# Reordering the first stage of a graph, expert and slicing kernel: load order, where the slicing-weight products stand, and which engine forms one low part

## The chip, the cores and the metric

The kernel runs on the 8 cores of one Trainium2 chip. Each core takes 16 of the 128 graphs and works alone, without communication. The time is the device time in microseconds of the slowest core; lower is better.

Each core has a matrix engine (TensorE, in the rows PE, its weight loads PEld), a vector engine (VectorE, DVE), an activation engine (ScalarE, ACT), a general engine (GpSimd, POOL) and a queue that issues the loads and stores (SyncE, SP). Each runs its own instructions in the order in which they were written; semaphores tie them together.

## The reference

Four residual layers over x of shape (128 graphs, 64 nodes, 128 features):

```python
x = x + gnn0(layernorm(x), adj)       # graph attention, softmax over masked scores, ELU
x = x + experts(layernorm(x))         # a shared expert and 8 routed ones, top 2
x = x + gnn1(layernorm(x), adj)       # graph attention, leaky ReLU, GELU
x = x + slicing(layernorm(x))         # slice attention with a state-space scan inside
```

The part that matters here is the first half. The expert layer is

```python
shared = gelu(x @ W1s + b1s) @ W2s + b2s
rw = softmax(x @ Wr); topw, topi = top_k(rw, 2); topw = topw / sum(topw)
mask = sum(one_hot(topi) * topw)
h = gelu(einsum('bsd,edf->bsef', x, W1p) + b1p)
routed = einsum('bsed,bse->bsd', einsum('bsef,efd->bsed', h, W2p) + b2p, mask)
```

and the slicing layer needs one product of its weights ahead of time: `(xm @ W_slice.T + b_slice) / temp` with `xm = x @ W_x.T + b_x` is computed as x times one effective weight, W_x @ W_slice.T / temp, formed once.

## The kernel before

The 1024 rows of a core stand in 8 tiles of 128, in two groups of 4 tiles. A name with a prime (A3') is the second group. The functions of the first layers are short stages; `FIRST_ORDER` (line 86) is a table that gives, for each engine, the order in which its stages are written, and `in_order` (line 105) writes them. Nothing else sets the order: an engine stands at a stage until the semaphores of that stage allow it, and everything written behind it stands too.

The stages that matter:

- A0 to A2: statistics (L141), moments (L148, L151), GpSimd's power for the reciprocal root (A1, L417) and the normalisation (L157) of the graph layer. A3: four transposes (L568) and ScalarE's copy to hT (L668). A4: pair scores (L173, L176); on VectorE A4 forms the mask term keep (L790). A5: masked scores and row maxima. E6: ScalarE's exponentials (L680). A6: hT times the graph weight (L580) and its copy to wh (L673). A7, A8: transposes and products with the attention (L587, L593). A9: z (L804, L807). A11: the ELU and the new X. B11, A12, A13: statistics, moments, GpSimd's power (L421) and normalisation ahead of the experts. A14: transposes (L600), copy (L698). A15: router products (L607), copy of the logits (L703), and on VectorE the high and low part of the transposed input, h2hi (L829) and h2lo (L831). A16, A17, R: softmax and top 2 of the router.
- The expert products run in bf16 with each operand split in a high and a low part: three products for one. W: a weight block of 128 x 1024 is loaded to w_stage (two buffers, so a load waits for the low part of the block two before), VectorE casts it to w_hi (L885), GpSimd subtracts to w_lo (L429). H-e: the first product of expert e, 4 banks of 3 products each (L529 to L531), then on ScalarE two GELUs a bank (L651, L652). L-e: VectorE forms g_lo from bank and g_hi (L752), which sets the bank free for H of the next expert. Y-e: the second product (L542 to L544). T-e: adds it to X, weighted.
- P0: GpSimd centres W_x (L486), TensorE forms the effective slicing weight in one bank: one product with the bias row (L634) and eight of 64 x 64 (L636). P1 on VectorE: P1-0 bounds the temperatures and takes their reciprocal (L915, L917), P1-1 divides the effective weight by them (L922), P1-4 bounds the decay rates (L936). P1 on GpSimd: masks for the last stage. P5-k: ScalarE casts a block of the scan's input weight (L726), GpSimd forms its low part (L497).
- Hot-n: n products of zeros (L616); Warm-k: products of zeros that wait for z, for the new X and for the second moments in turn (L621). Their results are not used.
- SyncE: K0 loads X, the graph weights for the scores, the mask and W0; K1 four small ones for the graph and router products and biases (A6 waits for these and W0, five in all); K2 the slicing weights; K3 the second half of X and the second mask.

GpSimd's W for e = 1 waits for the normalised input of the experts (A13), and for e = 2 for the normalisation of the second group (A2').

Of the kernel before, what the change touches and what calls it, by code (L numbers as in the profile page):

```python
# [17 lines left out]
ALU = mybir.AluOpType  # L18
# [65 lines left out]


FIRST_ORDER = {
    "tensor": """Hot-12 Hot-1 Hot-1 K1 A3 A4 Hot-7 A6 A7 A8 Hot-5 Warm-0 P0-0 Warm-1 Warm-2 A14 A15 Hot-2 H-0 A3' H-1 Y-0 H-2 A4'
        A6' Y-1 A18 A7' A8' A19 H-3 Y-2 H-4 Y-3 H-5 A14' Y-4 A15' H-6 Y-5 H-7 Y-6 H-8 Y-7 H-0' Y-8 A18' H-1' A19' Y-0'
        H-2' Y-1' C3 H-3' C4 H-4' Y-2' H-5' Y-3' C6 Y-4' C8 H-6' Y-5' H-7' Y-6' H-8' C12 Y-7' Y-8'""",
    "scalar": """K0 A3 E6 A6 A7 A10 A14 A15 P5-0 A16 H-0 H-1 A3' H-2 E6' A6' M0 P3-0 A18 A7' P6-0 P5-1 A10' H-3 H-4 P3-1 H-5 A14'  # L90
        P2-0 A15' P4-0 A16' H-6 H-7 H-8 P6-1 H-0' A18' H-1' P5-2 H-2' M0' C3 H-3' H-4' C6 P3-2 C7 H-5' C8 H-6' P5-3 H-7'
        H-8' C12 P6-2 P6-3""",
    "gpsimd": """P1-0 P1-1 P1-2 P1-3 K0 A1 P0-0 P1-4 W-0 A12 A1' W-1 W-2 P1-5 W-3 P5-0 W-4 W-5 A12' P0-1 P6-0 W-6 W-7 W-8 P5-1 C1
        C10 P6-1 P5-2 Z0 P5-3 P0-2 P4-0 P6-2 P6-3""",
    "vector": """K0 A0 A1 A2 A4 K1 A5 A4' W-0 A7 A9 A11 B11 A12 A0' A13 W-1 W-2 A15 A16 A1' P1-0 A17 A2' P1-4 L-0 R-0 W-3 L-1 A5'
        R-1 P1-1 W-4 L-2 A7' A9' M2 W-5 T-0 T-1 A11' P3-0 L-3 B11' A12' T-2 L-4 A13' W-6 W-7 T-3 L-5 C4 A16' A15' T-4
        W-8 L-6 A17' T-5 L-7 T-6 R-0' L-8 R-1' T-7 L-0' T-8 C0 P1-2 L-1' M2' C1 T-0' C2 P1-3 L-2' L-3' P3-1 C5 P2-0 L-4'
        T-1' T-2' C7 T-3' L-5' T-4' C9 C10 L-6' T-5' C11 L-7' T-6' L-8' C12 T-7' T-8'""",
    "sync": """K0 W-0 K1 K2 W-1 K3 W-2 P5-0 P0-0 W-3 P6-0 P6-1 P5-1 W-4 P1-0 W-5 W-6 W-7 W-8 P5-2 P6-2 P5-3 P7-0 P1-1 P6-3""",
}  # L100

POOL_BUILDS = 6
# [231 lines left out]
def first_layers(nc, m, dram):  # L334
    A, X, q, w, v = m.A, m.X, m.loads, m.w, m.v

    s = m.space.sems("a", """stats moments veps rstd normed hT_ps hT wh_ps wh scores mask masked rowmax negmax
        probs rden pT_ps pT av_ps z zneg zexp elu x1 stats2 moments2 veps2 rstd2 normed2 h2T_ps h2T h2hi h2lo
        logits_ps logits shift exped routed""")
# [4 lines left out]
    k_ = m.space.sems("k", "zeros zeroed identity ones preset wa scaled rank step w0 w1 w_hi w_lo")  # L344
# [3 lines left out]
    with nc.Block() as block:  # L348
# [65 lines left out]
        def _(pool):  # L414
# [7 lines left out]

            def W(_g, e):
                pool.wait_ge(k_.w_hi, e + 1)
                if e == 1:
                    pool.wait_ge(s.normed2, 1)
                elif e == 2:
                    pool.wait_ge(s.normed, GROUPS)
                pool.tensor_tensor(m.w_lo[:, e, :], m.w_stage[e % 2][:], m.w_hi[:, e, :],  # L429
                                   ALU.subtract).then_inc(k_.w_lo, 1)  # L430
# [74 lines left out]
            def Z0(_g):  # L505
# [5 lines left out]
                for sem in s:  # L511
                    pool.sem_clear(sem)

            stages = dict(K0=K0, A1=A1, A12=A12, W=W, P0=P0, P1=P1, P4=P4, P5=P5, P6=P6, Z0=Z0)
            in_order(FIRST_ORDER["gpsimd"], stages | second_layer_gpsimd(pool, m))

        @block.tensor
        def _(pe):
# [98 lines left out]

            def Warm(_g, k):
                pe.wait_ge((s.z, s.x1, s.veps2)[k], 1)
                for _ in range((4, 5, 4)[k]):  # L620
                    pe.matmul(psH[FFC - 1][:], m.zeros[:, 0:P], m.zeros[:], start=True, stop=True)  # L621

            def K1(_g):
# [5 lines left out]
            def P0(_g, _k):  # L629
# [117 lines left out]
        def _(dve):  # L747
# [135 lines left out]
            def W(_g, e):  # L883
                dve.wait_ge(w_in[e % 2], 16 * (e // 2) + 16)
                dve.tensor_copy(m.w_hi[:, e, :], m.w_stage[e % 2][:]).then_inc(k_.w_hi, 1)  # L885

            def K0(_g):
                dve.memset(m.zeros[:], 0.0).then_inc(k_.zeros, 1)
                dve.memset(m.end_row[:, 0:LASTD], 0.0)
                dve.memset(m.end_row[:, LASTD:], 1.0)  # L890
                dve.memset(m.ones[:], 1.0).then_inc(k_.ones, 1)
                dve.memset(A.attT[:], 0.0)
                dve.memset(m.C.attT[:], 0.0)
                for e in range(EXPERTS):
                    last = dve.memset(m.rank[:, e:e + 1], float(EXPERTS - e))
                last.then_inc(k_.rank, 1)
# [45 lines left out]
            def P3(_g, k):  # L942
# [1 line left out]
                dve.wait_ge(w.part, k + 1)  # L944
                dve.tensor_tensor(m.rows[:], m.rows[:], m.parts[k][:], ALU.subtract).then_inc(w.left, 1)

            stages = dict(L=L, T=T, W=W, M2=M2, A0=A0, A1=A1, A2=A2, A4=A4, A5=A5, A7=A7, A9=A9, A11=A11, B11=B11,
                          A12=A12, A13=A13, A15=A15, A16=A16, A17=A17, R=R, K0=K0, K1=K1, P1=P1, P2=P2, P3=P3)
            in_order(FIRST_ORDER["vector"], stages | second_layer_vector(dve, m))
    release(nc, s)  # L950
# [877 lines left out]
```

## Time and profile before

| | us |
|---|---|
| median of the runs shown | 321.68 |
| the runs shown | 320.5, 333.53, 321.68 |
| the profiled execution | 323.81 |
| its span, from first to last instruction on its slowest core (core 3) | 322.1 |
| the spans of its cores | 315.3 to 322.1 |
| busy on that core: TensorE, VectorE, ScalarE, GpSimd | 296.2, 241.1, 204.4, 100.0 |

The profile is one execution. Times in its rows are microseconds from the first instruction of a core. A row of the timeline has the start, the time it took, the engine, the line, the operation, what it writes and reads with the shapes, and how many equal ones it merges; in brackets the idle time ahead of it and what ended that. Starts of neighbours on one engine overlap a little. A busy TensorE is not a TensorE at its peak, and about the granted clock a row of the stretches gives the share of full speed: 1.00 is 2.4 GHz, 0.50 is 1.2 GHz.

### The profile page before, as it was taken

To read this page: it belongs to the slowest core of one execution; us is meant where nothing else is said; L and a number is where in the kernel's file an instruction comes from. 1 tells how busy PE (TensorE), PEld (TensorE's weight loads), DVE (VectorE), ACT (ScalarE), POOL (GpSimd) and SP (SyncE) were. 2 spreads that over 40 slices of the span, in tenths; PEclk is the share of its full clock that TensorE was granted. 3 is DMA by queue.
4 is the path that set the end of the run, shared out by engine and by line. 5 is a ranking of instruction groups with operands and counts; after the bars stand their busy time and mean duration, and the time that the engine had idled before them with its cause. 6 is when DMAs were issued, how large, how long until landed. Compare 5 with 4: busy or idle time off the path is not lost.

```text
span 322.1 us, 7501 instructions; the slowest of 8 cores (315.3 to 322.1 us)
## 1 busy us (share of the span) xinstructions
PE 296.2 (92%) x2919; PEld 191.3 (59%) x2919; DVE 241.1 (75%) x624; ACT 204.4 (63%) x367; POOL 100.0 (31%) x113
## 2 busy tenths in 40 slices
PE   7798798999999999996887899899999989999996
PEld 3453575765768488782565464675555555766564
DVE  5367968997998668979988799965799866199520
ACT  1315999999999999993474567846273751322341
POOL 5333644365001000772313032150262029133210
PEclk9798999999999999999999999999999995999999
DMA  5940682214200000100000000000000000000000
GB/s 115 204 158 1 166 248 91 65 32 143 76 2 2 1 2 3 36 0 0 2 2 1 2 16 4 4 6 1 2 18 0 2 15 2 16 11 2 8 12 16
DMA packets 8618, 12.00 MB, mean 37 GB/s; under 512 B 3771, under 2 KB 5317, under 8 KB 8582
## 3 DMA queue, kind: packets, MB, share of 16 engines
q1 hardware_dynamic: 8582, 11.51, 13.3%
q8 instruction: 23, 0.38, 0.5%
q14 instruction: 13, 0.11, 0.1%
HBM read 10.62 MB, written 0.52 MB: 35 GB/s over the span
## 4 chain that ended last, share of the span: by engine, by line
PE 32%; DVE 12%; issue 4%; POOL 2%; ACT 1%; DMA 1%; SPq 1%; ACTq 0%; POOLq 0%; DVEq 0%
PE bank L1065 6%; PE bank L1066 6%; PE bank L1067 6%; PE bank L1251 2%; PE bank L1294 2%; PE bank L1308 2%; POOL swbd L1435 1%; PE bank L1268 1%; PE bank L1231 1%; PE bank L1200 1%; DVE cv L1565 1%; DVE U L1502 1%; DVE rowmax_d L1468 1%; DMA R<-dAT 1%; SPq L1658 1%
## 5 line engine op out<-in xcount | busy, mean ns | idle before, releaser
L651 ACT ACTIVATE g_hi<-bank,b 128x512 bf16<-128x512 f32 x72 | 52.0, 722 | 1.8 <-PE bank L531 1.5
L752 DVE TENSOR_TENSOR g_lo<-bank,g_hi 128x512 bf16<-128x512 f32 x72 | 46.2, 683 | 7.9 <-ACT bank L652 7.6
L652 ACT ACTIVATE bank<-bank,b 128x512 f32<-128x512 f32 x72 | 50.5, 701 | 0.0
L542 PE MATMUL bank<-w_hi,g_hi 128*128 128x128 bf16 x288 | 49.2, 219 | 0.5 <-DVE g_lo L752 0.5
L543 PE MATMUL bank<-w_lo,g_hi 128*128 128x128 bf16 x288 | 49.2, 219 | 0.0
L544 PE MATMUL bank<-w_hi,g_lo 128*128 128x128 bf16 x288 | 49.2, 219 | 0.0
L542 PEld LDWEIGHTS bank<-w_hi,g_hi 128*128 128x128 bf16 x288 | 28.2, 98 | 2.2 <-DVE g_lo L752 0.7
L543 PEld LDWEIGHTS bank<-w_lo,g_hi 128*128 128x128 bf16 x288 | 28.2, 98 | 1.5
L529 PE MATMUL bank<-h2hi,w_hi 128*128 128x512 bf16 x72 | 27.4, 380 | 1.7 <-DVE g_lo L752 1.4
L544 PEld LDWEIGHTS bank<-w_hi,g_lo 128*128 128x128 bf16 x288 | 28.2, 98 | 0.0
L531 PE MATMUL bank<-h2hi,w_lo 128*128 128x512 bf16 x72 | 27.3, 379 | 0.0
L530 PE MATMUL bank<-h2lo,w_hi 128*128 128x512 bf16 x72 | 27.3, 379 | 0.0
L1435 POOL TENSOR_TENSOR swbd<-em_d,rden_d 64x512 f32<-64x512 f32 x8 | 12.3, 1543 | 40.0 <-DVE rden_d L1482 40.0
L429 POOL TENSOR_TENSOR w_lo<-w_stage,w_hi 128x1024 bf16<-128x1024 f32 x9 | 19.5, 2168 | 16.7 <-DVE w_hi L885 15.6
L1444 POOL TENSOR_TENSOR xd<-xtok,fd 128x512 f32<-128x512 f32 x8 | 10.0, 1249 | 44.1 <-DVE attT_c L1612 44.1
L1427 POOL TENSOR_TENSOR delta<-diag,dtm 128x512 f32<-128x512 f32 x16 | 18.1, 1153 | 5.2 <-DVE dtm L1545 4.6
L768 DVE SCALAR_TENSOR_TENSOR X<-bank,mask,X 128x128 f32<-128x128 f32 x64 | 17.9, 343 | 1.6 <-PE bank L544 1.3
L1065 PE MATMUL bank<-inw_hi,UT_hi 128*128 128x16 bf16 (+1 forms) x64 | 15.8, 291 | 0.0
L1066 PE MATMUL bank<-inw_lo,UT_hi 128*128 128x16 bf16 (+1 forms) x64 | 15.7, 290 | 0.0
L1067 PE MATMUL bank<-inw_hi,UT_lo 128*128 128x16 bf16 (+1 forms) x64 | 15.6, 287 | 0.0
L1065 PE MATMUL bank<-UT_hi,inw_hi 128*128 128x512 bf16 x40 | 15.2, 380 | 0.0
L1067 PE MATMUL bank<-UT_hi,inw_lo 128*128 128x512 bf16 x40 | 15.2, 379 | 0.0
(301 smaller groups left out, 710.7 us busy)
## 6 DMA issues: line engine op xcount, KB each, us to landing
w_stage<-in_experts SPq DMA_DIRECT2D x9, 512.0 KB, 5.3
inw_stage<-in_in_wT SPq DMA_DIRECT2D x4, 584.0 KB, 6.7
wo_stage<-in_hy_outT SPq DMA_DIRECT2D x4, 256.0 KB, 6.8
X<-in_x SPq DMA_DIRECT2D x2, 256.0 KB, 5.0
out_x<-X SPq DMA_DIRECT2D x8, 64.0 KB, 1.6
adj_a<-in_adj SPq DMA_DIRECT2D x1, 256.0 KB, 4.4
W_x<-in_W_x SPq DMA_DIRECT2D x1, 256.0 KB
adj_c<-in_adj SPq DMA_DIRECT2D x1, 256.0 KB, 6.8
```

The costliest lines, as they stand in the source:

```text
L529: pe.matmul(psH[k][:], m.w_hi[:, e, f], m.h2hi[:, at], start=True, stop=False)
L530: pe.matmul(psH[k][:], m.w_hi[:, e, f], m.h2lo[:, at], start=False, stop=False)
L531: pe.matmul(psH[k][:], m.w_lo[:, e, f], m.h2hi[:, at], start=False, stop=True).then_inc(c.hidden_ps, 1)
L542: pe.matmul(out, m.g_hi[e % 3][:, k, tok(t)], m.w_hi[:, e, d], start=(k == 0), stop=False)
L543: pe.matmul(out, m.g_hi[e % 3][:, k, tok(t)], m.w_lo[:, e, d], start=False, stop=False)
L544: last = pe.matmul(out, m.g_lo[e % 3][:, k, tok(t)], m.w_hi[:, e, d], start=False, stop=(k == FFC - 1))
L651: act.activation(m.g_hi[e % 3][:, k, :], psH[k][:], ACT.Gelu, bias=bias)
L652: act.activation(psH[k][:], psH[k][:], ACT.Gelu, bias=bias).then_inc(c.gelu, 1)
L752: dve.tensor_tensor(m.g_lo[e % 3][:, k, :], psH[k][:], m.g_hi[e % 3][:, k, :], ALU.subtract).then_inc(p.lo, 1)
L1065: pe.matmul(out, l_hi, r_hi, start=start, stop=False)
L1066: pe.matmul(out, l_hi, r_lo, start=False, stop=False)
L1067: return pe.matmul(out, l_lo, r_hi, start=False, stop=stop)
```

## The change

It edits the order table, three counts and one low part.

- SyncE: K1, the four small loads, stands ahead of W-0.
- TensorE: A6 ahead of the seven zero products Hot-7; P0-0 out of the place between Warm-0 and Warm-1 and behind H-0; two zero products (Hot-2) added between A14 and A15; Warm 5, 7 and 5 products instead of 4, 5 and 4.
- ScalarE: P5-0 from between A15 and A16 to behind A3'.
- GpSimd: W-0 ahead of P0-0, P1-4 behind W-2, W-1 gone.
- VectorE: W-1's low part is formed here, as a new stage V-1 behind the cast W-1; A0' moves from between A12 and A13 to behind A16, W-2 from behind W-1 to behind A2', A4' from behind A5 to behind W-2, P1-0 from ahead of A17 to behind A4', W-0 ahead of A7 directly behind A5.

The diff, cut; of the table two rows:

```diff
-    "sync": """K0 W-0 K1 K2 W-1 K3 W-2 P5-0 P0-0 W-3 P6-0 P6-1 P5-1 W-4 P1-0 W-5 W-6 W-7 W-8 P5-2 P6-2 P5-3 P7-0 P1-1 P6-3""",
+    "sync": """K0 K1 W-0 K2 W-1 K3 W-2 P5-0 P0-0 W-3 P6-0 P6-1 P5-1 W-4 P1-0 W-5 W-6 W-7 W-8 P5-2 P6-2 P5-3 P7-0 P1-1 P6-3""",
...
             def W(_g, e):
                 pool.wait_ge(k_.w_hi, e + 1)
-                if e == 1:
-                    pool.wait_ge(s.normed2, 1)
-                elif e == 2:
+                if e == 2:
                     pool.wait_ge(s.normed, GROUPS)
                 pool.tensor_tensor(m.w_lo[:, e, :], m.w_stage[e % 2][:], m.w_hi[:, e, :],
                                    ALU.subtract).then_inc(k_.w_lo, 1)
...
             def Warm(_g, k):
                 pe.wait_ge((s.z, s.x1, s.veps2)[k], 1)
-                for _ in range((4, 5, 4)[k]):
+                for _ in range((5, 7, 5)[k]):
                     pe.matmul(psH[FFC - 1][:], m.zeros[:, 0:P], m.zeros[:], start=True, stop=True)
...
+            def V(_g, e):
+
+                dve.wait_ge(k_.w_hi, e + 1)
+                dve.wait_ge(k_.w_lo, e)
+                dve.tensor_tensor(m.w_lo[:, e, :], m.w_stage[e % 2][:], m.w_hi[:, e, :],
+                                  ALU.subtract).then_inc(k_.w_lo, 1)
+
...
-            stages = dict(L=L, T=T, W=W, M2=M2, A0=A0, A1=A1, A2=A2, A4=A4, A5=A5, A7=A7, A9=A9, A11=A11, B11=B11,
+            stages = dict(L=L, T=T, W=W, V=V, M2=M2, A0=A0, A1=A1, A2=A2, A4=A4, A5=A5, A7=A7, A9=A9, A11=A11, B11=B11,
```

What the table does on the engines, as the instructions stand in a row. A line number of the changed kernel is lower by 8 to 10 for the same code up to the new stage. First TensorE from A8 (bank<-wh_a,attT_a) to the first product of H-0 (bank<-h2hi,w_hi), before:

```order
L593 MATMUL bank<-wh_a,attT_a 128x128 x4
L616 MATMUL bank<-zeros 128x512 x5
L621 MATMUL bank<-zeros 128x512 x4
L634 MATMUL bank<-b_slice,end_row 128x512
L636 MATMUL bank<-W_sT,W_x 128x64 x8
L621 MATMUL bank<-zeros 128x512 x9
L600 MATMUL bank<-ident,xh_a 128x128 x4
L607 MATMUL bank<-Wr,hT_a 64x8 x8
L616 MATMUL bank<-zeros 128x512 x2
L529 MATMUL bank<-h2hi,w_hi 128x512
```

and now, on to the second group's transposes (the second bank<-ident,xh_a); H-0's other products are left out:

```order
L583 MATMUL bank<-wh_a,attT_a 128x128 x4
L606 MATMUL bank<-zeros 128x512 x5
L611 MATMUL bank<-zeros 128x512 x17
L590 MATMUL bank<-ident,xh_a 128x128 x4
L606 MATMUL bank<-zeros 128x512 x2
L597 MATMUL bank<-Wr,hT_a 64x8 x8
L606 MATMUL bank<-zeros 128x512 x2
L519 MATMUL bank<-h2hi,w_hi 128x512
...
L521 MATMUL bank<-h2hi,w_lo 128x512
L624 MATMUL bank<-b_slice,end_row 128x512
L626 MATMUL bank<-W_sT,W_x 128x64 x8
L558 MATMUL bank<-ident,xh_a 128x128 x4
```

The slicing products (b_slice, W_sT) have moved from among the zero products to between H-0 and A3'; four more zero products stand in the Warm stages and two behind A14.

Then VectorE from the second group's normalisation A2' (xh_a) to the router's first maximum, before:

```order
L858 RECIPROCAL top<-top 128x4
L859 TENSOR_TENSOR rw<-rw,top 128x32
L157 TENSOR_SCALAR xh_a<-X,mv_a,rstd_a 128x128 x4
L936 TENSOR_SCALAR neg_a<-neg_a 128x16
L752 TENSOR_TENSOR g_lo<-bank,g_hi 128x512 x4
L866 TENSOR_REDUCE top<-rw 128x4
```

and now:

```order
L848 RECIPROCAL top<-top 128x4
L849 TENSOR_TENSOR rw<-rw,top 128x32
L149 TENSOR_SCALAR xh_a<-X,mv_a,rstd_a 128x128 x4
L875 CAST w_hi<-w_stage 128x1024
L780 TENSOR_SCALAR keep_a<-adj_a 128x256
L912 TENSOR_SCALAR temp<-temp 128x8
L914 RECIPROCAL itemp<-temp 128x8
L933 TENSOR_SCALAR neg_a<-neg_a 128x16
L742 TENSOR_TENSOR g_lo<-bank,g_hi 128x512 x4
L856 TENSOR_REDUCE top<-rw 128x4
```

The cast of W-2, the mask term A4' and the temperatures P1-0 now stand between A2' and L-0 (g_lo).

## Rows read from the trace of the kernel before

**Rows 1.** Spans and mean granted TensorE clock of two cores.

```profile
core 3: 322.1 us, clock 0.979
core 4: 315.3 us, clock 1.000
```

**Rows 2.** Stretches, core 3: us, busy PE PEld DVE ACT POOL, PEclk, DMA share, GB/s.

```profile
24.00:25.00 1.00, 1.00 (x4) 0.42 (x3) 1.00 (x5) 0.00 (x0) 0.00 (x0) 0.50 0.16 17
28.90:60.00 31.10, 26.50 (x255) 18.02 (x256) 25.53 (x69) 30.89 (x57) 15.35 (x14) 1.00 0.51 148
```

**Rows 3.** Timeline of TensorE, core 3: start, us, engine, line, what, [idle before].

```profile
10.85 2.77 PE L616 MATMUL bank<-zeros 128*128 128x512 bf16 x7
...
15.28 0.63 PE L587 MATMUL bank<-ident,p_a 128*128 128x128 f32 x4 [0.77 <-ACT wh_a L673]
...
19.80 1.12 PE L634 MATMUL bank<-b_slice,end_row 1*128 1x512 f32 x2
...
22.78 3.52 PE L621 MATMUL bank<-zeros 128*128 128x512 bf16 x9
26.09 0.93 PE L600 MATMUL bank<-ident,xh_a 128*128 128x128 f32 x4
...
28.89 0.39 PE L529 MATMUL bank<-h2hi,w_hi 128*128 128x512 bf16 x1
...
33.73 0.66 PE L568 MATMUL bank<-ident,xh_a 128*128 128x128 f32 x4 [2.08 <-DVE xh_a L157]
```

**Rows 4.** Timeline of VectorE, core 3.

```profile
18.04 0.69 DVE L804 TENSOR_TENSOR z_a<-bank,rden_a 128x512 f32<-128x512 f32 x1 [4.10 <-PE bank L593]
...
22.73 0.87 DVE L141 BATCH_NORM_STATS2 stats_a<-X 128x6 f32<-128x128 f32 x4
23.96 1.12 DVE L157 TENSOR_SCALAR xh_a<-X,mv_a,rstd_a 128x128 f32<-128x128 f32 x4 [0.36 <-POOL rstd_a L421]
24.99 1.29 DVE L885 CAST w_hi<-w_stage 128x1024 bf16<-128x1024 f32 x2
27.67 0.43 DVE L829 CAST h2hi<-hT_a 128x512 bf16<-128x512 f32 x1 [1.40 <-ACT hT_a L698]
...
30.84 2.83 DVE L157 TENSOR_SCALAR xh_a<-X,mv_a,rstd_a 128x128 f32<-128x128 f32 x4 [0.40 <-POOL rstd_a L417]
...
33.68 1.88 DVE L752 TENSOR_TENSOR g_lo<-bank,g_hi 128x512 bf16<-128x512 f32 x3
```

**Rows 5.** Timeline of GpSimd, core 3.

```profile
30.70 2.12 POOL L429 TENSOR_TENSOR w_lo<-w_stage,w_hi 128x1024 bf16<-128x1024 f32 x1
```

**Rows 6.** Timeline of ScalarE, core 3.

```profile
28.46 1.17 ACT L726 CAST inw_hi<-inw_stage 128x1168 bf16<-128x1168 f32 x1
...
31.07 0.69 ACT L651 ACTIVATE g_hi<-bank,b 128x512 bf16<-128x512 f32 x1
...
35.65 0.74 ACT L651 ACTIVATE g_hi<-bank,b 128x512 bf16<-128x512 f32 x1
...
45.55 1.28 ACT L680 ACT_TABLE_LOAD   x1
```

**Rows 7.** Timeline of GpSimd and VectorE in the last stage, core 3.

```profile
269.46 2.05 POOL L1427 TENSOR_TENSOR delta<-diag,dtm 128x512 f32<-128x512 f32 x2
272.10 2.96 POOL L1427 TENSOR_TENSOR delta<-diag,dtm 128x512 f32<-128x512 f32 x2 [0.59 <-DVE B L1593]
...
272.75 1.41 DVE L1603 TENSOR_TENSOR K<-comb,Gm 128x512 f32<-128x512 f32 x1
```

**Rows 8.** Two stretches of core 6, columns as in rows 2.

```profile
28.80:32.20 3.40, 1.39 (x7) 0.42 (x5) 3.00 (x6) 3.39 (x6) 2.57 (x2) 1.00 0.00 0
32.20:35.60 3.40, 3.32 (x10) 1.70 (x11) 3.10 (x8) 3.01 (x6) 3.23 (x7) 0.50 0.85 160
```

**Rows 9.** Timeline of ScalarE, core 6.

```profile
29.61 0.69 ACT L651 ACTIVATE g_hi<-bank,b 128x512 bf16<-128x512 f32 x1
...
45.24 1.28 ACT L680 ACT_TABLE_LOAD   x1
```

More of the change, by code:

```diff
@@ L86 @@
 FIRST_ORDER = {
[L87 to L98, printed above, removed]
-    "sync": """K0 W-0 K1 K2 W-1 K3 W-2 P5-0 P0-0 W-3 P6-0 P6-1 P5-1 W-4 P1-0 W-5 W-6 W-7 W-8 P5-2 P6-2 P5-3 P7-0 P1-1 P6-3""",
[5 rows of a table added]
 }
```

4 rows, old and new, of the table FIRST_ORDER are left out of this document.

## The prediction

> **What bounds the kernel now.** I read the cores first, then the stretches of the slowest one, then its engines row by row up to the third expert product. The time is that of the slowest core: core 3 needs 322.1 us where core 4 needs 315.3 [rows 1]. The profiled execution took 323.81 us, 1.7 more than core 3's span and 2.1 more than the median of the runs shown (321.68). I work out a difference on core 3 and add it to both.
>
> From the first expert product on, ScalarE sets the pace: in the 31.1 us from 28.90 it is busy for 30.89, TensorE for 26.50 [rows 2]. The reader is to see there that ScalarE has no room: work added to it in this stretch, or a start of it made later, moves the end by as much. Before that stretch a chain of small operations over VectorE, ScalarE, GpSimd and TensorE decides when H-0 starts (28.89 on TensorE). On core 3 TensorE's granted clock is at its lower level, 1.2 GHz, from 24 to 25 us [rows 2], after a stretch filled by the slicing products and zero products. Nine zero products run from 22.78 for 3.52 us, and the transposes A14 behind them start at 26.09 [rows 3], although their input, normalised from 23.96 for 1.12 us, is ready at 25.08 [rows 4].
>
> **The front, up to H-0 (its start on TensorE is called t0).**
> A6 ahead of the seven zero products: before, the seven hold TensorE from 10.85 for 2.77 us, and A7 later waits 0.77 us for the copy of A6's result [rows 3]. With A6 first that wait can go, but the zero products then stand ahead of A7: a gain between 0 and 0.77. I take 0.5, as ScalarE's exponentials hold the copy too.
> P0-0 away from here: the slicing products fill TensorE from 19.80 to 22.78, 2.98 us [rows 3], beside a VectorE chain that does not wait for them. Taking them out gains only what they and the zero products behind them make A14 late: 26.09 against 25.08 plus about 0.05, 0.96 us. A14 itself takes 0.93 us there, and four transposes of its shape take 0.66 at 33.73 [rows 3]: 0.27 more at the higher clock. The Warm stages now issue 17 zero products instead of 13, but only five stand directly ahead of A14: 5 x 0.39 = 1.95 us even at 1.2 GHz, done by 25 us. The two zero products between A14 and A15 (0.43 us) lie in the 0.65 us that ScalarE's copy takes anyway, from A14's end at 27.02 to 27.67 [rows 3, 4].
> V-1 on VectorE: a subtraction of 1024 columns that it did not do before. Bounds: a two-input operation of half the width, 0.69 us [rows 4], and GpSimd's same operation, 2.12 us [rows 5]. I take 1.3, near twice the 0.69. A13 ends at 25.08 - 0.5 = 24.58, the cast of W-1 brings 25.2 (two casts take 1.29, so 0.6 each [rows 4]), V-1 26.5. A15 (27.67 before) could start at 27.67 - 0.5 - 0.96 - 0.27 = 25.94, so V-1 gives back 0.5; at 0.69 it would be hidden, at 2.12 it gives back 1.4. Its wait for GpSimd's first subtraction is over by then: GpSimd now does that one first.
> Front in all: -0.5 - 0.96 - 0.27 + 0.5 = -1.2 us, H-0 at 27.7. A0' leaves the wait for GpSimd's power, where it cost nothing, and comes back behind A16 (below).
>
> **The loads.** W-0 is issued behind four small loads instead of ahead of them, and its cast stands on VectorE ahead of A7 and A9. VectorE idles 4.10 us ahead of z at 18.04 [rows 4]; that hides a delay of one load by four short issues, so nothing. If the weights came over 4 us later, A9 would be late by the rest. W-3's load is released by V-1 instead of GpSimd's second subtraction, some microseconds earlier; its cast stands behind the first router round, so that gains nothing. P0-0's own inputs come from GpSimd long before H-0, and its result is read only after H-2.
>
> **Between H-0 and H-1.** ScalarE loses the cast P5-0 (1.17 us at 28.46 [rows 6]) ahead of the exponential and the table load, so H-0 begins there up to 1.1 us earlier. By itself that is worth nothing: what counts is when H-1 can begin on ScalarE, 35.65 before, which is t0 + 6.76 [rows 6].
> TensorE: H-0's twelve products fill 28.89 to 31.65, 0.216 apart, then TensorE idles 2.08 us until xh [rows 3]. P0-0 now goes there: t0 + 2.6 + 2.98 = 5.6, A3' 0.7 more, 6.3, the first bank of H-1 0.8 more, so ScalarE could begin H-1 at t0 + 7.2, 0.4 later than before. 2.1 us of the moved products lie in idle time.
> VectorE: the normalisation A2' takes 2.83 us from 30.84, where the same work takes 1.12 [rows 4], because GpSimd's subtraction began at 30.70 and ran 2.12 [rows 5]. This stall goes, as GpSimd no longer forms the second low part. What is late next is the queue ahead of L-0. A2' starts at t0 + 1.95 + 0.87 (A0' is now ahead of it [rows 4]) = 2.82 and ends at 3.94; the cast of W-2 ends at 4.5, A4' at 4.8 (half the columns of the 0.43 us cast at 27.67 [rows 4]). The cast of W-2 releases GpSimd's subtraction, 2.12 us, at about 4.6, while A4' runs. Next on VectorE is P1-0's small TENSOR_SCALAR. Does it run ahead of GpSimd's operation or behind it? In the rows of the last stage two of GpSimd's delta products, ready at 272.10, take 2.96 us instead of 2.05, and VectorE's operation at 272.75 takes 1.41, where one of its size takes 0.69 [rows 7, 4]: each waited for the other in turn, and the waiting GpSimd operation got in ahead of VectorE's next. I take the same here. P1-0 ends at 6.75, the two other small ones (under 0.43 each, I take 0.4 together) at 7.15, the first part of L-0 at 7.8, the first bank of H-1 at 8.7, and H-1 begins on ScalarE at t0 + 8.75: 2.0 us later than before. P0-0 is then hidden. Bounds: 0.4 (no stall, TensorE decides) and 2.5 (GpSimd's following small operations get in too, some 0.5).
> The Trainium skill (SBUF — State Buffer, Who interferes with whom) puts it as a port that VectorE and GpSimd share: issue order decides who blocks, and whichever starts first holds it for its whole instruction. The stalled A2' agrees (2.83 us). By that rule the sum below is 322.0 if P1-0 issues ahead of GpSimd's subtraction and 323.6 if behind.
>
> **P5-0 behind A3'.** Its 1.17 us, about 1.1 with the overlap of neighbours, now lie between H-1 and H-2, where ScalarE runs without a gap until the table load at 45.55 [rows 6]. All of it is on the path: +1.1.
>
> **Sum.** -1.2 + 2.0 + 1.1 = +1.9 us: 325.7 against the profiled 323.81, 323.6 against the median. That is 0.6%, inside the 2% (6.4 us) that a measurement of this kernel can tell from no change.
>
> **Rivals.**
> *No stall behind W-2.* P1-0 is ready within hundredths of a microsecond of GpSimd's operation and may get in first. L-0's first part is then done by t0 + 5.9 and TensorE decides: -1.2 + 0.4 + 1.1 = +0.3, 322.0 us. For it: the closeness. Against it: the operation at 272.75.
> *The clock falls behind the moved products (slower).* P0-0 kept TensorE filled before 23 us and yet the clock was lower at 24 to 25 [rows 2, 3]; behind H-0 the same products could bring that loss to H-1. Core 6 shows the price: TensorE is busy 1.39 of 3.40 us, the next stretch runs at 0.50 of full clock [rows 8], and from H-0 to the table load ScalarE takes 45.24 - 29.61 = 15.63 us against 45.55 - 31.07 = 14.48 on core 3, 1.15 more [rows 9, 6]. It decides if it falls on the core that ends last: 323.6 + 1.15 = 324.8. Against it: H-0, at full rate, stands directly ahead.
> *The front gives nothing back.* Where the clock stays at 2.4 GHz, A14 is not held. If such a core ends last, for reasons that lie later in its run, the 1.2 us are missing: +3.1, or up to +3.4 with V-1's cost, about 325.0. For it: H-0's lateness by the 1.7 us named above is only a part of the 6.8 us between cores 3 and 4. Against it: a core like core 4 would first have to lose those 6.8.
>
> **How the numbers follow.** Stall as forecast 0.40; no stall 0.28; lower clock behind P0-0 0.17; front without gain 0.15. The time is that of the first, 323.6. Low end: no stall, A6 worth 0.77, V-1 hidden: 322.0 - 0.27 - 0.5 = 321.2, less the 1.2 by which the lowest run shown lies under the median: 320.0. High end: front without gain and the lower clock, 325.0 + 1.15 = 326.2, and a little of the same spread: 327.0. Faster by over 2% would be under 315.2, slower over 328.1; no case reaches either without the spread of runs: 0.03 and 0.04, within 2% 0.93.
>
> **What would show it.** Right: P1-0's TENSOR_SCALAR near 2 us long, and the first part of L-0 later after H-0's start than the 4.8 us of before (33.68 - 28.89 [rows 4, 3]); ScalarE idle ahead of H-1; the cast P5-0 between hT's copy and H-2 with no gap beside it; A2' at 1.1 us; V-1 near 1.3; H-0 earlier on cores that had the low clock. Wrong: P1-0 at 0.2 us, a low clock on TensorE during H-0 or H-1, an H-2 that ends no later after H-0 than before, or a time under 320.

## The result, and the profile after

The changed kernel took 323.94 us (median of 6 runs, 323.22 to 325.79) against 321.53 for the kernel before in the same rounds: a ratio of 1.0097, 95% interval 1.0075 to 1.012. On another chip it was 1.007 (1.0043 to 1.0098, run e12 below). It is slower by 0.4% to 1.2%, less than the 2% that one measurement of this kernel separates, but both intervals exclude no change. The forecast was 323.6. In some executions the cores of a die run at a lower granted clock and take some per cent longer (333.53 us, once, among those of the kernel before); ratios and mean spans below leave these out.

The spans and clocks of three cores of the profiled execution (323.86 us):

```profile
core 2: 322.1 us, clock 0.977
core 3: 320.0 us, clock 0.989
core 4: 319.0 us, clock 0.995
```

The slowest span is 322.1, as it was [rows 1], but on another core, and for another reason. To see where time went I cut every core's span at two points of its rows: the start of H-0 on TensorE and the exponential's table load on ScalarE behind H-2. Means over the eight cores:

| | to H-0 | H-0 to table load | from there to the end | span |
|---|---|---|---|---|
| before | 27.48 | 16.81 | 273.63 | 317.92 |
| after | 26.44 | 20.63 | 273.47 | 320.54 |
| difference | -1.04 | +3.82 | -0.16 | +2.62 |

The front gives back 1.04 (forecast 1.2), the stretch behind it costs 3.82 (forecast 3.1), the remaining 273 us do nothing on the mean. No single core shows the 1.2: cores 0 and 4, which had no low clock in front, start H-0 0.26 and 0.01 later than before, and core 3 starts it 2.89 earlier (28.89 to 26.00). Core 3's end came 2.1 earlier although its middle stretch grew by 4.84, as a stretch at the lower clock late in its run (265.7 to 272.5 us) was not there this time: from the table load to the end it had taken 276.6 us, where core 4 took 272.5. The forecast was worked out on core 3, so its terms can be held against the rows, and its time against the median.

The stretches on core 3, columns as in [rows 2]:

```profile
24.00:25.00 1.00, 0.76 (x18) 0.58 (x18) 1.00 (x2) 0.35 (x1) 0.00 (x0) 1.00 0.00 0
...
29.70:33.00 3.30, 2.62 (x21) 2.28 (x20) 3.27 (x8) 2.85 (x5) 2.35 (x3) 0.97 0.52 172
33.00:36.40 3.40, 2.58 (x7) 0.95 (x8) 3.26 (x11) 1.10 (x2) 1.97 (x10) 0.50 0.76 225
36.40:39.80 3.40, 3.40 (x17) 1.75 (x16) 2.91 (x7) 3.28 (x7) 2.13 (x1) 0.53 0.49 167
```

The low clock at 24 to 25 us [rows 2] is gone. In its place stands one from 32.8 to 39.6, in the very stretch in which H-1 runs, and there ScalarE is busy for 1.10 of 3.40 us. TensorE's rows:

```profile
11.31 1.67 PE L606 MATMUL bank<-zeros 128*128 128x512 bf16 x7
...
19.30 2.78 PE L611 MATMUL bank<-zeros 128*128 128x512 bf16 x12 [1.28 <-DVE X L803]
23.07 0.66 PE L590 MATMUL bank<-ident,xh_a 128*128 128x128 f32 x4 [1.00 <-DVE xh_a L149]
...
26.00 0.39 PE L519 MATMUL bank<-h2hi,w_hi 128*128 128x512 bf16 x1 [0.42 <-DVE h2lo L821]
...
28.69 1.12 PE L624 MATMUL bank<-b_slice,end_row 1*128 1x512 f32 x2
29.74 2.00 PE L626 MATMUL bank<-W_sT,W_x 64*128 64x64 f32 x16
31.67 0.66 PE L558 MATMUL bank<-ident,xh_a 128*128 128x128 f32 x4
33.82 0.59 PE L519 MATMUL bank<-h2hi,w_hi 128*128 128x512 bf16 x1 [1.50 <-DVE g_lo L742]
34.20 0.63 PE L520 MATMUL bank<-h2lo,w_hi 128*128 128x512 bf16 x1
```

A14 now waits for its input (1.00 idle) instead of standing behind zero products, and takes 0.66 instead of 0.93 [rows 3]. P0-0 and A3' run right behind H-0. Then TensorE is idle for 1.50, and what it waits for is L-0. H-1's products stand 0.43 apart, twice the 0.216 of full clock. VectorE and GpSimd say why:

```profile
12.12 0.69 DVE L875 CAST w_hi<-w_stage 128x1024 bf16<-128x1024 f32 x1 [1.19 <-DMA w_stage<-in_experts]
...
15.97 0.69 DVE L794 TENSOR_TENSOR z_a<-bank,rden_a 128x512 f32<-128x512 f32 x1 [3.08 <-PE bank L583]
...
23.65 1.23 DVE L881 TENSOR_TENSOR w_lo<-w_stage,w_hi 128x1024 bf16<-128x1024 f32 x1
24.80 0.42 DVE L819 CAST h2hi<-hT_a 128x512 bf16<-128x512 f32 x1
...
28.86 1.12 DVE L149 TENSOR_SCALAR xh_a<-X,mv_a,rstd_a 128x128 f32<-128x128 f32 x4 [0.67 <-POOL rstd_a L409]
29.89 0.69 DVE L875 CAST w_hi<-w_stage 128x1024 bf16<-128x1024 f32 x1
30.49 0.29 DVE L780 TENSOR_SCALAR keep_a<-adj_a 128x256 f32<-128x256 int32 x1
30.69 2.12 DVE L912 TENSOR_SCALAR temp<-temp 128x8 f32<-128x8 f32 x1
32.84 0.20 DVE L914 RECIPROCAL itemp<-temp 128x8 f32<-128x8 f32 x1
...
32.99 2.48 DVE L742 TENSOR_TENSOR g_lo<-bank,g_hi 128x512 bf16<-128x512 f32 x4
```

```profile
30.65 2.12 POOL L419 TENSOR_TENSOR w_lo<-w_stage,w_hi 128x1024 bf16<-128x1024 f32 x1 [1.91 <-DVE w_hi L875]
```

P1-0's operation on 128x8 elements takes 2.12 us. GpSimd's subtraction began 0.04 us ahead of it and lasts as long. That is so on all eight cores (0.03 to 0.04 ahead, and 2.11 or 2.12 us long). The Trainium skill (SBUF — State Buffer, Who interferes with whom) says that VectorE and GpSimd share one pair of ports to the on-chip memory SBUF, and that whoever issues first gets it for its whole instruction; by that rule, the trace agrees. ScalarE, core 3:

```profile
27.84 0.69 ACT L641 ACTIVATE g_hi<-bank,b 128x512 bf16<-128x512 f32 x1
...
35.30 0.69 ACT L641 ACTIVATE g_hi<-bank,b 128x512 bf16<-128x512 f32 x1 [2.75 <-PE bank L521]
...
40.30 0.60 ACT L658 COPY hT_a<-bank 128x512 f32<-128x512 f32 x1
40.77 1.18 ACT L716 CAST inw_hi<-inw_stage 128x1168 bf16<-128x1168 f32 x1
42.78 0.69 ACT L641 ACTIVATE g_hi<-bank,b 128x512 bf16<-128x512 f32 x1 [0.82 <-PE bank L521]
...
47.50 1.28 ACT L670 ACT_TABLE_LOAD   x1
```

ScalarE idles 2.75 us ahead of H-1, where it had no gap [rows 6]. The cast P5-0 stands between hT's copy and H-2, and here H-2 is late by another 0.82, because TensorE was still at 1.2 GHz. On five of the eight cores there is no such gap, and H-1 to H-2 takes 6.3 us (5.1 before).

Core 2 ends last. Its front shows what core 3's does not (ez is the first operation of the ELU, on VectorE directly behind z):

```profile
13.32 0.69 DVE L875 CAST w_hi<-w_stage 128x1024 bf16<-128x1024 f32 x1 [2.08 <-DMA w_stage<-in_experts]
...
17.01 1.32 DVE L797 TENSOR_SCALAR ez_a<-z_a 128x512 f32<-128x512 f32 x1
```

```profile
14.09 2.12 POOL L419 TENSOR_TENSOR w_lo<-w_stage,w_hi 128x1024 bf16<-128x1024 f32 x1 [7.63 <-DVE w_hi L875]
16.17 1.88 POOL L476 TENSOR_TENSOR W_x<-W_x,W_x_end 64x1016 f32<-64x1016 f32 x1
```

W-0's weights land late, its subtraction pushes the centring of P0-0 to 16.17 to 18.05, and ez, begun at 17.01, takes 1.32 us where it takes 0.43 on core 3, until just after GpSimd is done. That is the smaller part of its lateness. A low clock from 20.8 to 24.2 us holds A14, which starts 1.68 behind the start of its input (1.17 on core 3), and two more at 55 and 181 us cost 2.0: from the table load to the end core 2 takes 274.5, core 3 272.5.

### The profile page after: what moved, and what is told of

The parts are those of the page before. It is cut to its first block, busy times and chain, and to the rows that moved or that the text cites. A ratio compares the mean times of both kernels' runs of the same rounds, so it can differ in the third digit from the quotient of the medians.

```text
span 322.1 us, 7512 instructions; the slowest of 8 cores (319.0 to 322.1 us)
## 1 busy us (share of the span) xinstructions
PE 297.5 (92%) x2925; PEld 191.0 (59%) x2925; DVE 243.6 (76%) x625; ACT 204.6 (64%) x367; POOL 98.0 (30%) x112
## 4 chain that ended last, share of the span: by engine, by line
PE 32%; DVE 12%; issue 4%; POOL 2%; ACT 1%; SPq 1%; DMA 1%; ACTq 0%; POOLq 0%; DVEq 0%
PE bank L1062 6%; PE bank L1063 6%; PE bank L1064 6%; PE bank L1248 2%; PE bank L1291 2%; PE bank L1305 2%; POOL swbd L1432 1%; PE bank L1228 1%; PE bank L1265 1%; PE bank L1197 1%; DVE cv L1562 1%; DVE U L1499 1%; DVE rowmax_d L1465 1%; SPq L1655 1%; PE bank L1127 1%
## 5 line engine op out<-in xcount | busy, mean ns | idle before, releaser
L642 ACT ACTIVATE bank<-bank,b 128x512 f32<-128x512 f32 x72 | 49.8, 692 | 0.0
L519 PE MATMUL bank<-h2hi,w_hi 128*128 128x512 bf16 x72 | 28.6, 398 | 2.6 <-DVE g_lo L742 2.5
L520 PE MATMUL bank<-h2lo,w_hi 128*128 128x512 bf16 x72 | 28.6, 397 | 0.0
L521 PE MATMUL bank<-h2hi,w_lo 128*128 128x512 bf16 x72 | 28.4, 395 | 0.0
L419 POOL TENSOR_TENSOR w_lo<-w_stage,w_hi 128x1024 bf16<-128x1024 f32 x8 | 17.4, 2176 | 26.7 <-DVE w_hi L875 26.7
L1063 PE MATMUL bank<-UT_lo,inw_hi 128*128 128x512 bf16 x40 | 15.2, 379 | 0.0
L519 PEld LDWEIGHTS bank<-h2hi,w_hi 128*128 128x128 bf16 x72 | 7.3, 101 | 12.6 <-DVE g_lo L742 3.6
L1062 PE MATMUL bank<-inw_hi,UT_hi 128*128 128x16 bf16 (+1 forms) x64 | 14.8, 275 | 0.0
```

What stands on the lines that cost most here:

```text
L519: pe.matmul(psH[k][:], m.w_hi[:, e, f], m.h2hi[:, at], start=True, stop=False)
L520: pe.matmul(psH[k][:], m.w_hi[:, e, f], m.h2lo[:, at], start=False, stop=False)
L521: pe.matmul(psH[k][:], m.w_lo[:, e, f], m.h2hi[:, at], start=False, stop=True).then_inc(c.hidden_ps, 1)
L642: act.activation(psH[k][:], psH[k][:], ACT.Gelu, bias=bias).then_inc(c.gelu, 1)
L1062: pe.matmul(out, l_hi, r_hi, start=start, stop=False)
L1063: pe.matmul(out, l_hi, r_lo, start=False, stop=False)
```

## The experiments

Two theories were open. Mine: the stall of P1-0 sets H-1 and P5-0 adds its length. The rival: the moved slicing products and the lower clock behind them do it. Later sets try the parts of the change one at a time on the kernel before. Each set ran beside the kernel before on its chip. "Mean span" is the mean over the runs and their eight cores, for the kernel and, in brackets, for before.

| run | median us | ratio, 95% interval | mean span |
|---|---|---|---|
| e1: after, W-2's cast behind the small operations | 322.69 | 1.0047 (1.0019 to 1.0076) | 319.16 (317.72) |
| e2: after, P5-0 back | 324.3 | 1.0102 (1.0072 to 1.0132) | 320.86 (317.72) |
| e3: after, P0-0 back | 325.26 | 1.0128 (1.0102 to 1.0155) | 321.35 (317.72) |
| e4: after, loads back | 325.62 | 1.0147 (1.0113 to 1.0181) | 321.61 (317.72) |
| e5: e1 and P5-0 back | 322.67 | 1.0042 (1.001 to 1.0073) | 318.50 (317.55) |
| e6: e5, centring first | 323.09 | 1.0039 (1.0012 to 1.0066) | 319.06 (317.55) |
| e7: e6, V-1 later | 323.74 | 1.0073 (1.0041 to 1.0105) | 319.62 (317.55) |
| e8: before, loads and A6 alone | 321.3 | 1.0007 (0.9976 to 1.0038) | 318.04 (317.55) |
| e9: before, V-1 alone | 319.93 | 0.9966 (0.994 to 0.9993) | 316.82 (317.42) |
| e10: before, P0-0 behind H-0 alone | 322.19 | 1.001 (0.9984 to 1.0036) | 318.15 (317.42) |
| e11: before, P0-0 behind H-1 | 324.86 | 1.0105 (1.0071 to 1.0139) | 320.20 (317.42) |
| e12: after again | 323.53 | 1.007 (1.0043 to 1.0098) | 320.45 (317.42) |

**e1, the stall.**

```diff
-vector: A2' W-2 A4' P1-0 P1-4 L-0
+vector: A2' A4' P1-0 P1-4 W-2 L-0
```

> After, with the cast of W-2 moved on VectorE behind A4', P1-0 and P1-4, so that GpSimd's W-2 subtraction starts when the small operations are done. Stall theory: P1-0's TENSOR_SCALAR falls from 2.11 to about 0.2 us, L-0's first part starts near 5.4 us after H-0 on TensorE instead of 7.0, TensorE (P0-0, then A3', done at 6.3) decides next, and ScalarE's H-1 comes 5.5 to 6.1 us after its H-0 instead of 7.46: 1.4 to 1.9 us less, time near 322.3. Rival, the moved slicing products and the lower clock behind them decide H-1: the distance H-0 to H-1 stays over 7 us and the time at 323.9 although the stall is gone.

P1-0 takes 0.17 on all cores, and H-1 comes on ScalarE 5.17 or 5.18 us after H-0 on four of them, 5.6 to 6.4 on the others (7.46 in after). VectorE and ScalarE of core 1:

```profile
30.77 0.17 DVE L912 TENSOR_SCALAR temp<-temp 128x8 f32<-128x8 f32 x1
...
31.12 0.69 DVE L875 CAST w_hi<-w_stage 128x1024 bf16<-128x1024 f32 x1
31.73 2.48 DVE L742 TENSOR_TENSOR g_lo<-bank,g_hi 128x512 bf16<-128x512 f32 x4
```

```profile
33.70 0.69 ACT L641 ACTIVATE g_hi<-bank,b 128x512 bf16<-128x512 f32 x1 [0.45 <-PE bank L521]
```

and its clock, with P0-0 still behind H-0:

```profile
29.70:33.10 3.40, 3.40 (x24) 2.48 (x23) 3.37 (x12) 3.40 (x7) 1.21 (x1) 1.00 0.73 132
33.10:36.50 3.40, 3.40 (x32) 2.10 (x30) 3.19 (x10) 2.95 (x6) 3.32 (x11) 1.00 0.63 189
```

The stall theory holds: from H-0 to the table load the mean falls from 20.63 to 18.40 us. The ratio is 1.0047 and the mean span 1.4 over that of before, about half of what the change costs (3.0 in e12). Some of the 2.2 us is lost again in front, where nothing was edited: W-0's cast starts at 13.3 on the mean of the cores (12.4 in after), ez takes 0.67 to 1.88 us, and H-0 comes at 27.20 instead of 26.44. The rival keeps a share: on four cores the clock stays up behind P0-0, as here, on the four with the longer distance it still falls at H-1.

**e2, P5-0 back.**

```diff
-scalar: A14 A15 A16 H-0 H-1 A3' P5-0 H-2
+scalar: A14 A15 P5-0 A16 H-0 H-1 A3' H-2
```

> After, with the cast P5-0 back on ScalarE between A15 and A16. Path theory: the 1.1 us between hT's copy and H-2 go, from ScalarE's H-1 to the table load 9.9 to 10.0 us instead of 11.0 on cores with H-1 and H-2 at the same clock; H-0 on ScalarE comes 0.35 us later, which costs nothing because VectorE sets H-1: time 1.1 lower, 322.8. Rival, TensorE at its lower clock sets H-2 (on cores 1 and 3 ScalarE waited 0.82 us ahead of H-2 even so): gain 0 to 0.4, 323.5 to 323.9.

The rival is right: no gain. ScalarE of core 4, with the cast gone from its place:

```profile
40.50 0.62 ACT L658 COPY hT_a<-bank 128x512 f32<-128x512 f32 x1
42.58 0.69 ACT L641 ACTIVATE g_hi<-bank,b 128x512 bf16<-128x512 f32 x1 [1.47 <-PE bank L521]
```

ScalarE waits for TensorE in the time it saved: the low clock in H-1 makes H-2 late. While the stall stands, P5-0 costs little.

**e3, P0-0 back.**

```diff
-tensor: Warm-0 Warm-1 ... H-0 P0-0 A3'
+tensor: Warm-0 P0-0 Warm-1 ... H-0 A3'
-                for _ in range((5, 7, 5)[k]):
+                for _ in range((4, 5, 4)[k]):
```

> After, with the slicing products P0-0 back between Warm-0 and Warm-1 and the zero products back to 4, 5 and 4. Clock theory: the lower clock moves from the start of H-1 back to the stretch ahead of A14 on most cores; H-1 comes on ScalarE about 6.9 us after H-0 instead of 7.46 (the stall still holds L-0) and cores 1 and 3 get back 1.15, but H-0 comes 0.5 to 1.5 us later on the cores whose clock falls in front: time within 0.7 of 323.9. Rival, the lower clock in H-1 comes from TensorE's wait for VectorE and not from the slicing products: the clock still falls at H-1, the distance stays at 7.4, and with the front as before the time rises to 324.5 or more.

The distance stays at 7.36 to 7.46 on seven cores, and on these the low clock falls at H-1, although the slicing products no longer stand there (core 2, 35.3 to 38.7 us):

```profile
35.30:38.70 3.40, 3.03 (x7) 1.19 (x9) 3.19 (x12) 1.73 (x3) 1.38 (x7) 0.51 0.86 250
```

So the moved products are not needed to bring it. In their place TensorE waits longer here (core 0: 1.26 us for A2', then 3.13 for L-0). That a wait alone brings it is not shown: before the change TensorE waited 2.08 us ahead of A3' [rows 3], and of the eight cores only core 6 had a low clock there [rows 8]. Four cores have one at 21 to 25 us as well, as before the change, and the mean span is higher than in e12 (3.6 over before, against 3.0).

**e4, loads back.**

```diff
-sync: K0 K1 W-0 K2
+sync: K0 W-0 K1 K2
```

> After, with the load of W-0 back ahead of the four small loads of K1 on SyncE's queue. Theory that the load order costs: the cast of W-0 on VectorE comes near 11.2 us instead of 12.4 on the mean of the cores, GpSimd's first subtraction and P0-0's centring are done before ez, and ez's TENSOR_SCALAR falls to 0.43 from up to 1.32 on cores 1 and 2; H-0 is 0.3 to 0.9 earlier on those cores, time 323.5 or a little under. Rival, as the prediction had it, the order of these loads is hidden: H-0 and the time stay within 0.3 us.

Neither theory named what came. The cast of W-0 starts at 10.8 to 11.3 and ez takes 0.43 everywhere, as the first theory had it, but H-0 comes later, at 26.3 to 30.0. TensorE of core 1:

```profile
12.41 1.21 PE L570 MATMUL bank<-W,hT_a 128*128 128x128 f32 x8 [2.39 <-DMA W<-in_L_gnn_W]
13.41 3.19 PE L606 MATMUL bank<-zeros 128*128 128x512 bf16 x7
```

A6, now ahead of the zero products, waits 2.39 us for the graph weights (0.52 in after, and for VectorE); on the eight cores the wait is 0.99 to 2.52. On the four where it is 1.94 or more the zero products behind it run at 1.2 GHz, 0.43 apart. The order of the loads is what makes A6's new place possible; the two belong together.

**e5 to e7, combinations.**

```diff
 e5 = e1 and e2
 e6 = e5 and
-gpsimd: A1 W-0 P0-0 A12
+gpsimd: A1 P0-0 W-0 A12
 e7 = e6 and
-vector: A13 W-1 V-1 A15 A16 A0' A1' A17 A2'
+vector: A13 W-1 A15 A16 A0' A1' A17 V-1 A2'
```

> The cast of W-2 behind the small operations, as in e1, and the cast P5-0 back between A15 and A16 as well. Path theory, where TensorE is not slowed: from ScalarE's H-1 to the table load 9.9 us instead of the 10.9 that e1 shows on its cores 1, 2, 5 and 7, and the time about 1.0 under e1's, near 321.7 (ratio to before 1.001). Rival, TensorE sets H-2 here too, as it did with P5-0 back alone: 10.6 or more, ratio over 1.003.

From H-1 to the table load 9.99 to 10.01 us on the five cores at full clock, 10.9 in e1: with the stall gone, P5-0 costs its 0.93. On core 4 of e5 H-0 to the table load is 43.11 - 26.11 = 17.0 us; 16.67 on core 4 before. The 0.33 left is P0-0 ahead of A3' (e10, where P0-0 alone is moved, has the same 17.0 on its two cores at full clock). Yet the median is e1's. The mean span is 0.95 over before, where e1's was 1.4; in the profiled execution the slowest core, which decides, had a low clock from 10 us on (H-0 at 30.07) and two more at 55 and 181.

> As e5, and on GpSimd the centring of P0-0 ahead of W-0's subtraction, as before the change. Port theory of the front: ez's TENSOR_SCALAR takes 0.43 us on every core (0.67 to 1.88 in e1), the normalised input of A14 comes 0.5 to 1.0 earlier on the mean of the cores, the time 0.5 to 1.0 under e5's, ratio 0.998. Rival: the cast of W-0 is late by itself because its load lands late, or the slowest core is set by a lower clock later in the run: no change against e5 within 0.3.

The port theory of the front named the port rightly and the remedy wrongly: ez takes 1.45 to 2.64 us on seven cores. GpSimd's centring waits for the slicing inputs until 13.9 to 16.7 us in this order of loads (core 3):

```profile
14.19 1.88 POOL L476 TENSOR_TENSOR W_x<-W_x,W_x_end 64x1016 f32<-64x1016 f32 x1 [8.30 <-DMA rows<-in_out_b]
16.03 2.12 POOL L419 TENSOR_TENSOR w_lo<-w_stage,w_hi 128x1024 bf16<-128x1024 f32 x1
```

With the centring first, GpSimd's subtraction runs into ez on seven cores; with the subtraction first (e5) the centring did so on three (ez 0.90 to 1.23, elsewhere 0.43). The ratio is e5's, the mean span 1.5 over before instead of 0.95.

> As e6, and V-1 on VectorE behind A17, ahead of A2', instead of ahead of A15. If V-1 costs the front what the prediction said (0.5): H-0 on TensorE 0.4 to 0.5 earlier after A14 than in e6 (3.2 to 3.3 us drop to 2.5), A2' 0.6 later after H-0, H-1 on ScalarE not later by more than 0.2; ratio 0.3 us under e6. Rival: what the front gains, A2' and L-0 give back: same time as e6.

V-1's price is as said: A14 to H-0 falls from 2.93 to 2.52 us on the undisturbed cores, and H-1 comes 7.2 after H-0's start on TensorE instead of 7.0. The remaining gain of 0.2 is not seen: the interval overlaps e6's and the mean span is higher (2.1 over before, against 1.5). Why is open; ez, 0.43 to 2.88 us here, varies by more than the gain.

**e8, loads and A6 alone.**

```diff
-sync: K0 W-0 K1 K2
+sync: K0 K1 W-0 K2
-tensor: A3 A4 Hot-7 A6 A7
+tensor: A3 A4 A6 Hot-7 A7
```

> The kernel before with two parts of the change alone: the four loads of K1 ahead of W-0's, and A6 ahead of the seven zero products. If these two carry the gain of the front: z starts at 15.9 to 16.6 us on all cores (16.0 to 18.0 before), no lower clock between 9 and 13 us, H-0 to the table load as before (14.5 on ScalarE), time 0.5 to 1.5 under before, ratio 0.995 to 0.998. Rival, the slowest core is set by the lower clock behind the slicing products and later ones, which stay: ratio 0.999 to 1.002.

z starts at 16.0 to 16.3 on all cores and no low clock stands between 9 and 13 us, as hoped. But the ratio is 1.0007. VectorE and GpSimd of core 5:

```profile
18.62 2.50 DVE L813 SCALAR_TENSOR_TENSOR X<-z_a,X 128x512 f32<-128x512 f32 x1
```

```profile
17.93 2.64 POOL L429 TENSOR_TENSOR w_lo<-w_stage,w_hi 128x1024 bf16<-128x1024 f32 x1
```

On each core one of the two operations behind ez, both with two SBUF inputs, takes 1.5 to 1.8 us longer, beside GpSimd's late first subtraction: what z gains is given back. The Trainium skill (SBUF — State Buffer, Who interferes with whom) has a VectorE instruction with two SBUF inputs contend with a GpSimd instruction that reads SBUF; by that rule, the trace agrees, and here both were held (GpSimd's takes 2.12 alone; it was held on three cores). After the change GpSimd does W-0 first and P1-4 later, which spares it most of this.

**e9, V-1 alone.**

```diff
-gpsimd: A12 A1' W-1 W-2
+gpsimd: A12 A1' W-2
-vector: A13 W-1 W-2 A15 A16 A1'
+vector: A13 W-1 V-1 A15 A16 W-2 A1'
...
-                if e == 1:
-                    pool.wait_ge(s.normed2, 1)
-                elif e == 2:
+                if e == 2:
...
```

> The kernel before with one part of the change alone: V-1 on VectorE ahead of A15 forms the second low part, GpSimd no longer does, and the cast of W-2 stands behind A16. Theory that the stall of A2' was hidden: A2' falls from 2.83 to 1.12 us and L-0 starts over 1 us earlier after H-0, but ScalarE's H-1 stays 4.57 us after its H-0, because ScalarE has no gap there; V-1 makes h2hi 0.3 to 0.5 later on cores at full clock: mean span of the cores 0 to 0.5 up (before: 317.6), ratio 1.000 to 1.002. Rival, the stall held H-1: the distance falls under 4.4 and the ratio is 0.998 or less.

The mechanism is the first theory's. A2' takes 1.11 (core 0), L-0 starts 3.7 us after H-0 instead of 4.8, and ScalarE's H-1 stays 4.57 after H-0 and the table load 14.46 to 14.50, as before:

```profile
29.30 1.11 DVE L157 TENSOR_SCALAR xh_a<-X,mv_a,rstd_a 128x128 f32<-128x128 f32 x4 [0.40 <-POOL rstd_a L417]
...
30.41 0.68 DVE L750 TENSOR_TENSOR g_lo<-bank,g_hi 128x512 bf16<-128x512 f32 x1
```

The time is nearer the rival's: 0.9966, with a mean span 0.6 under that of before, the one version that is faster than both kernels. The interval ends at 0.9993, so among this many versions the gain wants a second set. In the profiled execution the mean span is 1.0 under that of before: 0.24 lies ahead of H-0 (27.24), 0.15 from there to the table load, 0.6 behind it. No core has a low clock between 26 and 178 us, where core 6 before had two stretches. Whether V-1 causes that, or it fell so, is open.

**e10, P0-0 behind H-0 alone.**

```diff
-tensor: Warm-0 P0-0 Warm-1 ... H-0 A3'
+tensor: Warm-0 Warm-1 ... H-0 P0-0 A3'
-                for _ in range((4, 5, 4)[k]):
+                for _ in range((5, 7, 5)[k]):
```

> The kernel before with one part alone: P0-0 behind H-0, and the zero products 5, 7 and 5. No stall on VectorE is added. Theory that the products cost little there and free the front: no lower clock at 20 to 23 us, H-0 on TensorE at 26.4 on the mean of the cores instead of 27.5, ScalarE's H-1 4.8 to 4.9 us after H-0 instead of 4.57; mean span 0.5 to 1.0 down, ratio 0.997 to 0.999. Rival, the clock falls behind the moved products: lower clock in H-1 on most cores, the distance 5.3 or more, H-0 to the table load 16 or more instead of 14.5, ratio 1.002 or more.

Both, on different cores. H-0's mean is 26.65. On cores 0 and 3 H-1 comes 4.82 after H-0, as the first theory had it. On the others it is 6.2 to 7.9, the clock low during H-0 or H-1 (core 2, which has both):

```profile
26.60:30.00 3.40, 3.18 (x8) 1.21 (x8) 2.87 (x12) 3.37 (x6) 2.74 (x2) 0.50 0.00 0
30.00:33.40 3.40, 3.40 (x20) 2.03 (x18) 3.13 (x9) 3.32 (x6) 2.40 (x2) 1.00 0.57 179
33.40:36.80 3.40, 3.40 (x14) 2.10 (x13) 2.72 (x9) 0.29 (x1) 1.80 (x9) 0.50 0.84 121
```

Gain and loss cancel in the slowest core's time, 1.001; the mean span rises by 0.7. Ahead of that H-0 TensorE waits at A14 and A15; the full change has two more zero products between them, and there no core has the low clock in H-0. That they are the reason was not tried by itself, and one core of e3, which keeps them, has the low clock in H-0 (26.6 to 30.0 us).

**e11, P0-0 behind H-1.**

```diff
-tensor: H-0 A3' H-1 Y-0 H-2 A4' A6' Y-1 A18
+tensor: H-0 A3' H-1 P0-0 H-2 A4' A6' Y-0 Y-1 A18
```

(and P0-0 and the zero products in front as in e10)

> The kernel before with P0-0 behind H-1, Y-0 behind A6', and the zero products 5, 7 and 5: a version meant to take the front's gain without touching the stretch between H-0 and H-1. If it holds: H-0 at 26.4 on the mean, H-1 4.57 us after H-0 on ScalarE, from H-1 to the table load at most 10.3 (9.9 before), mean span 0.7 to 1.0 down, ratio 0.996 to 0.998. Rival, P0-0 delays H-2 there: 10.9 or more from H-1 to the table load, ratio 1.000 or more.

H-0 starts at 26.1 to 27.0 on seven cores, and where the clock is full H-1 comes 4.57 after it on ScalarE, the table load 10.2 later, as the first theory had it. And the time rose by 1%. The loss lies further on. ScalarE's groups, 43 to 110 us, core 1:

```profile
L661 ACT COPY maskT<-bank 8x512 f32<-8x512 f32 x2 | 1.1, 572 | 2.0 <-PE bank L552 2.0
```

ScalarE waits 2.0 us for A18, which now stands behind Y-0 and Y-1; H-2 to H-3 takes 16.1 us instead of 14.2.

**e12, after again.**

> The changed kernel once more, unchanged, beside the others of this set. Both theories: ratio between 1.0075 and 1.012, P1-0's TENSOR_SCALAR 2.1 us on all cores, lower clock in H-1 on 7 or 8 cores. Theory that its front moves with the landing of W-0's weights: ez's TENSOR_SCALAR is longer on those cores whose cast of W-0 is later (0.43 where it starts by 12.4 us, over 1 us where it starts after 13); rival: no such relation.

The ratio of 1.007 is a little under the range that both theories gave; its interval overlaps the first one. P1-0 takes 2.11 or 2.12 on all cores, and all eight have the low clock in H-1. ez takes 1.27 where W-0's cast starts at 13.02 and 1.83 at 13.76, 0.43 where it starts by 12.40; core 1 (13.21) also has 0.43, as its z came only at 18.45, past GpSimd's work.

## Why the forecast came out

Its time and sign hold, and so does its mechanism, the stall; that the time is met to 0.3 us is in part luck. The forecast adds 1.9 us; the medians differ by 2.4 and the mean spans of the profiled executions by 2.6, as the stretch behind H-0 cost 0.7 more than said. And the forecast was worked out on core 3, where no sum like it came out (-2.89, +4.84 and -4.06 us in the three parts). A sign that the prediction had named for being wrong, a low clock on TensorE during H-1, came on every core. Of the steps these held and these did not.

- **The front as a whole** was near on the mean (-1.04 against -1.2), as an average of cores that gained up to 2.89 and cores that gained nothing. A14 starts 1.17 us behind its input's first part (2.13 on core 3 before), which is the 0.96; V-1 takes 1.23 (1.3 said), and A14 to H-0 is longer by 0.40 on core 4 (0.5 said). There V-1 takes back all that was gained (A14 starts 0.39 earlier, H-0 0.01 later), as the third rival said of cores at full clock. Two sums of the prediction are off without moving the forecast: that rival's "up to +3.4" would be 3.6 with its own 0.5 for V-1, and five zero products at 1.2 GHz take 2.15 us, not 1.95, as they stand 0.43 apart (e4).
- **"So nothing" on the loads failed.** W-0's cast starts later, at 12.4 on the mean of the cores (11.5 before), GpSimd's two operations move into ez on cores 1 and 2 (1.10 and 1.32 us; 0.43 to 0.85 before), and A6's gain rests on that same order (e4). The 0.5 for A6 was too plain: z starts at 15.9 to 16.6, which six cores had before, too; the gain is where a core had the low clock early, as core 3 (18.04 to 15.97).
- **The stall** came on all eight cores and with its size (2.12). On core 3 A2' starts 2.86 after H-0 (2.82 said), P1-0 ends at 6.81 (6.75), and L-0's first part starts at 7.0 and ends at 7.7 (7.8). But H-1 reached ScalarE at 9.30 after H-0 instead of 8.75: the first bank ran at 1.2 GHz. On core 5, whose clock fell only behind that bank, it was 8.73 (26.62 to 35.35). So the term of 2.0 measured 2.5 on cores 3 and 4.
- **The lower clock** was taken for a rival of the stall, with 0.17, and tied to P0-0. It came together with the stall, on all eight cores. With the stall and without the products in that place it came on seven (e3), with the products and without the stall on four (e1); what brings it is not shown beyond that. It cost the 0.55 just named (0.6 on core 5, there ahead of H-2), and 1.1 more on cores 1 and 3, where H-2 still ran into it.
- **P5-0** was sized rightly (H-1 to table load 11.0 instead of 9.9 on cores such as 4), but not as a term of its own: with the stall there, taking it out gains nothing (e2); without the stall 0.93 (e5).
- **P0-0** was hidden behind the stall as said; by itself it costs 0.33 (0.4 said).

Taken apart in steps past H-0, from 20.34 us on core 4 of after to 16.67 on core 4 of before: without the stall and its clock 17.95 (core 1 of e1, 2.4 less), with P5-0 back as well 17.0 (core 4 of e5, 0.95 less), and the last 0.33 is P0-0. All the cores taken but after's had the full clock there. What remains open is why e9 is faster than before by more than its front, and which core gets a low clock late in its run; 2 us of such stretches (four cores of after, at 54 and 180 us) are as large as the effect of the change. What fixes when W-0's weights land, and with it ez, is open too.

## What to carry to other kernels

A tiny VectorE operation queued behind a cast that releases a long GpSimd operation pays for that whole operation (here 2.12 us instead of 0.17): look at what stands behind the release, not at its own length, and put the cast last. Moving work off a waiting engine can still lose when it lands where another engine has no gap, and two costs in the same wait don't add: undo them together before you judge one. With a time set by the slowest of eight cores, compare the mean of the cores stage by stage as well; it told terms of 0.3 us apart where medians did not.

## What the runs showed of the hardware that was not expected

GpSimd starting 0.03 to 0.04 us earlier was enough to hold VectorE's operation on 128x8 elements for 2.10 to 2.13 us (0.17 in e1), on every core and in every run of that order. Operations with two SBUF inputs (SCALAR_TENSOR_TENSOR, 0.69 alone) were held too, to 2.52 us (e8). The 512 KB load of W-0, issued four small loads later, held its cast back by about 0.9 us on the mean. In after, TensorE's clock fell during a wait of 1.5 us for VectorE or just behind it, and stayed at 1.2 GHz through half or more of H-1's twelve matmuls.
